# Row copies of x and the context made on the chip, and the first read produced turned, in the head of a two-layer Flamingo block

## The edit

- The packed tensor loses the row-major copies of x and ctx (together 256 KB of a core's 638 KB, which the page lists as transfers of 128, 274, 172 and 64 KB). Two head transfers remain, and the third is gone.
- TensorE turns x (for the statistics) and ctx (for its row copy and the centred copy) by identity matmuls; VectorE takes its statistics from the PSUM bank.
- The read is multiplied with the probabilities that carry the row gain, and comes out turned, added in PSUM to the centred x. The row gain is spread by a transpose. The row-major read is one 256-column matmul between chunks 0 and 1 of unit 0, added in PSUM to x, and the statistics of the first feed-forward norm are taken from it.
- The router's matmuls move from behind unit 1 to behind unit 0, ahead of the spread of the deviation; they use x without the deviation, which the logits' add multiplies in.
- The floor of the row sum and of the row maximum is a constant column in each tile; fewer empty matmuls; ScalarE's Gelu table is loaded after the copies of the turned x.

```diff
@@ -40,16 +40,15 @@
 PAIR_SLOTS, SPLIT_SLOTS, HID_SLOTS = 12, 6, 3
 
 
-X_T, CTX_T, X, MASK = 0, D, 2 * D, 3 * D
+X_T, CTX_T, MASK = 0, D, 2 * D
 GAINS = MASK + S // 4
-CTX = GAINS + 4
-GATE0 = CTX + D
+GATE0 = GAINS + 4
 GATE_B = GATE0 + KD * E0
 B1 = GATE_B + E0
 GATE1 = B1 + FIRST1 * CHUNKS
 PACK = GATE1 + KD * E1
 
-WARM_START, WARM_SCORE0, WARM_SOFTMAX0, WARM_NORM2 = 8, 2, 5, 2
+WARM_START, WARM_SOFTMAX0, WARM_NORM2 = 8, 1, 2
 
 
 ROUTE_STEP, TURN_STEP, B2_STEP = 1, 4, 6
...
+        ctx_rows = sb("ctx_rows", [P, D])
         gate_sb = [packed[:, GATE0:GATE_B].rearrange("p (k e) -> p k e", k=KD),
                    packed[:, GATE1:PACK].rearrange("p (k e) -> p k e", k=KD)]
         gate_b = packed[:, GATE_B:B1]
-        gains = packed[:, GAINS:CTX]
+        gains = packed[:, GAINS:GATE0]
         b2_sb = sb("b2_sb", [E0, D])
...
@@ -221,7 +223,6 @@
                     sp.dma_start(down_of(v), w_last).then_inc(pair_in[v % PAIR_SLOTS], 16)
 
             sp.dma_start(packed[:, X_T:CTX_T], pack[:, X_T:CTX_T]).then_inc(first_in, 16)
-            sp.dma_start(packed[:, CTX:GATE1], pack[:, CTX:GATE1]).then_inc(third_in, 16)
             sp.dma_start(up_of(0).rearrange("p k f -> p (k f)"), w_first).then_inc(first_up_in, 16)
             for v in range(FIRST1):
                 load_pair(v)
...
@@ -250,8 +251,7 @@
             pool.wait_ge(const_ready, 5)
             root(0)
             pool.wait_ge(rstd_ready, 1)
-            pool.tensor_scalar(minus_scale[:], rstd[:], -float(D) ** -0.5, None, ALU.mult).then_inc(scales_ready, 1)
-            pool.tensor_scalar(score_scale[:], rstd[:], float(D) ** -0.5, None, ALU.mult).then_inc(scales_ready, 1)
+            pool.tensor_scalar(score_scale[:], rstd[:], float(D) ** -0.5, None, ALU.mult).then_inc(scale_ready, 1)
             root(1)
             pool.wait_ge(shifted_ready, 1)
...
@@ -296,9 +296,15 @@
                             first_use(0, k)
                         m = nc.tensor.matmul(dst[:, c * S:(c + 1) * S], up_of(v)[:, k, c * P:(c + 1) * P],
                                              (xr_t if v == 0 else xt)[:, k, :], start=k == 0, stop=k == KD - 1)
-                    if v == 0 and c == 1:
-                        spread_deviation(1)
+                    if v == 0 and c == 0:
+
+                        pe.wait_ge(ctx_rows_ready, 1)
+                        nc.tensor.matmul(ps_o[1][:, 0:D], probs_g[:], ctx_rows[:], start=False, stop=True
+                                         ).then_inc(read0_done, 1)
                 m.then_inc(up_done, 1)
+                if v == 0:
+                    gate(0)
+                    spread_deviation(1)
 
             def up_shared_part(part):
                 pe.wait_ge(sh_up_in, 16)
@@ -361,7 +367,7 @@
             def gate(layer):
                 dst = (ps_m[:, 0:E0], ps_o[1][:, D:D + E1])[layer]
                 for k in range(KD):
-                    m = nc.tensor.matmul(dst, (xt, xc_t)[layer][:, k, :], gate_sb[layer][:, k, :], start=k == 0,
+                    m = nc.tensor.matmul(dst, (xr_t, xc_t)[layer][:, k, :], gate_sb[layer][:, k, :], start=k == 0,
                                          stop=k == KD - 1)
                 m.then_inc(logits_done, 1)
 
@@ -372,7 +378,11 @@
             for k in range(KD):
                 m = nc.tensor.matmul(ps_a[:, 0:S], mean_of[:], x_in_t[:, k, :], start=k == 0, stop=k == KD - 1)
             m.then_inc(mean_done, 1)
-            keep_warm(WARM_SCORE0)
+
+            for k in range(KD):
+                m = nc.tensor.matmul(ps_o[1][:, k * P:(k + 1) * P], x_in_t[:, k, :], ident[:], start=k == 0,
+                                     stop=k == KD - 1)
+            m.then_inc(rows_turned, 1)
             pe.wait_ge(second_in, 16)
             pe.wait_ge(xc_ready, 1)
             for k in range(KD):
@@ -381,21 +391,30 @@
             for k in range(KD):
                 m = nc.tensor.matmul(ps_m[:, 0:1], ctx_t[:, k, :], mean_of[:, 0:1], start=k == 0, stop=k == KD - 1)
             m.then_inc(ctx_mean_done, 1)
+            for k in range(KD):
+                m = nc.tensor.matmul(ps_a[:, k * P:(k + 1) * P], ctx_t[:, k, :], ident[:], start=k == 0,
+                                     stop=k == KD - 1)
+            m.then_inc(ctx_turned, 1)
+
+            for k in range(KD):
+                nc.tensor.matmul(ps_up[k][:, 0:S], ident[:], xc_t[:, k, :], start=True, stop=False)
+
+            pe.wait_ge(var_ready, 1)
+            for k in range(KD):
+                nc.tensor.matmul(ps_o[1][:, k * P:(k + 1) * P], x_in_t[:, k, :], ident[:], start=k == 0, stop=False)
             keep_warm(WARM_SOFTMAX0)
             pe.wait_ge(probs_ready, 1)
-            nc.tensor.transpose(ps_b[:, 0:S], probs[:], ident[:]).then_inc(probs_turned, 1)
-            pe.wait_ge(probs_t_ready, 1)
+            nc.tensor.transpose(ps_b[:, 0:S], probs[:, 0:S], ident[:]).then_inc(probs_turned, 1)
+            pe.wait_ge(gain_ready, 1)
+            pe.wait_ge(ctx_low_ready, 1)
+            nc.tensor.transpose(ps_m[:, 0:S], row_gain[:].broadcast_to([P, P]), ident[:]).then_inc(gain_spread, 1)
+            pe.wait_ge(probs_g_ready, 1)
             pe.wait_ge(ctx_c_ready, 1)
             for k in range(KD):
-                nc.tensor.matmul((ps_o[1], ps_a)[k][:, 0:P], probs_t[:], ctx_c[:, k * P:(k + 1) * P], start=True,
-                                 stop=True).then_inc(read0_done, 1)
-            nc.tensor.matmul(ps_m[:, 0:1], probs_t[:], ctx_low[:], start=True, stop=True).then_inc(read0_mean, 1)
-            for k in range(KD):
-                pe.wait_ge(x_ready, k + 1)
-                nc.tensor.transpose(ps_up[k][:, 0:S], xn[:, k * P:(k + 1) * P], ident[:]).then_inc(x_turned, 1)
+                nc.tensor.matmul(ps_up[k][:, 0:S], ctx_c[:, k * P:(k + 1) * P], probs_g[:], start=False, stop=True
+                                 ).then_inc(x_turned, 1)
             up(0)
             up(1)
-            gate(0)
             for v in range(2, FIRST1):
                 up(v)
                 if v == TURN_STEP:
@@ -421,7 +440,7 @@
             keep_warm(WARM_NORM2)
             for k in range(KD):
                 pe.wait_ge(xn_ready[k], 1)
-                nc.tensor.matmul(ps_turn[k][:, 0:D], xn[:, k * P:(k + 1) * P], ctx_sb, start=True, stop=True
+                nc.tensor.matmul(ps_turn[k][:, 0:D], xn[:, k * P:(k + 1) * P], ctx_rows[:], start=True, stop=True
                                  ).then_inc(score1_done, 1)
             pe.wait_ge(ctx_tg_ready, 1)
             pe.wait_ge(score1_ready, 1)
@@ -499,7 +518,7 @@
                 nc.scalar.activation(act_sb[:, at % 2, 0:chunks, :].rearrange("p c s -> p (c s)"), src, ACT.Silu
                                      ).then_inc(act_done, 1)
 
-            act.dma_start(packed[:, CTX_T:CTX], pack[:, CTX_T:CTX]).then_inc(second_in, 16)
+            act.dma_start(packed[:, CTX_T:GATE1], pack[:, CTX_T:GATE1]).then_inc(second_in, 16)
             act.dma_start(b2_sb[:], b2).then_inc(b2_in, 16)
             nc.scalar.preload_act_table(ACT.Exp)
             act.wait_ge(second_in, 16)
@@ -507,19 +526,19 @@
 
             act.wait_ge(ctx_mean_done, 1)
             nc.scalar.activation(ctx_low[:], ps_m[:, 0:1], ACT.Copy, scale=-1.0).then_inc(ctx_low_ready, 1)
+            act.wait_ge(ctx_low_ready, 1)
+            act.wait_ge(ctx_turned, 1)
+            nc.scalar.activation(ctx_c[:], ps_a[:, 0:D], ACT.Identity, bias=ctx_low[:]).then_inc(ctx_c_ready, 1)
             act.wait_ge(max_ready, 1)
-            act.wait_ge(scales_ready, 2)
-            nc.scalar.activation(probs[:], masked[:], ACT.Exp, bias=neg_max[:], scale=score_scale[:]
+            act.wait_ge(scale_ready, 1)
+            nc.scalar.activation(probs[:, 0:S], masked[:, 0:S], ACT.Exp, bias=neg_max[:], scale=score_scale[:]
                                  ).then_inc(probs_ready, 1)
-            act.wait_ge(ctx_low_ready, 1)
-            act.wait_ge(third_in, 16)
-            nc.scalar.activation(ctx_c[:], ctx_sb, ACT.Identity, bias=ctx_low[:]).then_inc(ctx_c_ready, 1)
             act.wait_ge(probs_turned, 1)
             nc.scalar.activation(probs_t[:], ps_b[:, 0:S], ACT.Copy).then_inc(probs_t_ready, 1)
-            nc.scalar.preload_act_table(ACT.Gelu_apprx_tanh)
             for k in range(KD):
                 act.wait_ge(x_turned, k + 1)
                 nc.scalar.activation(xr_t[:, k, :], ps_up[k][:, 0:S], ACT.Copy).then_inc(x_kept, 1)
+            nc.scalar.preload_act_table(ACT.Gelu_apprx_tanh)
             upper_weights(0)
             for v in range(FIRST1):
                 gelu(v)
@@ -612,7 +631,8 @@
 
             def shift0():
                 dve.wait_ge(logits_done, 1)
-                link(nc.vector.tensor_tensor(logits[:], ps_m[:, 0:E0], gate_b, ALU.add))
+                dve.wait_ge(rstd_ready, 2)
+                link(nc.vector.scalar_tensor_tensor(logits[:], ps_m[:, 0:E0], rstd[:], gate_b, ALU.mult, ALU.add))
                 link(nc.vector.tensor_reduce(row_max[:], logits[:], AX_X, ALU.max))
```

(80 more changed lines are left out.)

## The program it belongs to

```python
def reference(x, ctx, mask, g_xattn, g_ffn, ...):      # x, ctx: (8, 128, 256) float32
    # masked softmax attention over ctx; readout = softmax(LN(x) ctx^T / 16) ctx
    x = x + tanh(g_xattn[0]) * masked_attention(layernorm(x), ctx, mask)
    # 8 experts of width 1024, top 2: h = gelu(LN(x) w1 + b1); h w2 + b2, weighted
    x = x + tanh(g_ffn[0]) * moe_gelu(layernorm(x), gate_w, gate_b, w1, b1, w2, b2)
    # sigmoid scores over the feature axis
    x = x + tanh(g_xattn[1]) * sigmoid_attention(layernorm(x), ctx, ctx)
    # 64 experts of width 176, top 6, and a shared gated expert of width 352
    x = x + tanh(g_ffn[1]) * moe_silu(layernorm(x), ...)
    return x
```

## Where the time went without the edit

| | |
|---|---|
| time, median of 3 runs | 171.27 us (171.15 to 171.63) |
| time of the profiled execution | 151.48 us |
| its span, slowest core | 149.7 us (149.1 to 149.7 over the cores) |
| busy share of the span | PE 95%, PEld 91%, DVE 75%, ACT 62%, POOL 4% |
| granted TensorE clock | 1.000 on six cores, 0.989 on two |
| bytes moved, queue q1's share of 16 engines | 42.00 MB, 84.5% |

### One profiled run, no edit

One profiled execution on the slowest core, in us unless ns is written; L12 is line 12 of the kernel. 1 busy time (PEld: TensorE's weight loads), 2 busy tenths in 40 slices (PEclk: granted clock), 3 DMA queues, 4 the chain that ended last, 5 costly groups with the idle time before them and its releaser, 6 DMA issues.

```text
span 149.7 us, 2929 instructions; the slowest of 8 cores (149.1 to 149.7 us)
## 1 busy us (share of the span) xinstructions
PE 142.9 (95%) x1107; PEld 136.0 (91%) x1107; DVE 111.9 (75%) x199; ACT 92.9 (62%) x169; POOL 5.3 (4%) x16
## 2 busy tenths in 40 slices
PE   7979989999999999979999999999999999999992
PEld 8859889989999999867999999999999999999992
DVE  0477896778977887767589987776787776777862
ACT  3175856765777765567659877656677556776330
POOL 2201400000000000001100000000000000000000
DMA  5999999999999999999999999999999999600001
GB/s 130 210 301 296 346 341 337 324 328 350 306 331 339 352 320 303 328 355 333 315 328 363 326 324 341 328 346 355 315 346 337 337 333 358 198 2 0 4 0 35
DMA packets 6653, 42.00 MB, mean 281 GB/s; under 512 B 744, under 2 KB 1264, under 8 KB 1904
## 3 DMA queue, kind: packets, MB, share of 16 engines
q1 hardware_dynamic: 6480, 41.53, 84.5%
q10 hardware_dynamic: 160, 0.29, 0.7%
HBM read 41.69 MB, written 0.13 MB: 279 GB/s over the span
## 4 chain that ended last, share of the span: by engine, by line
PE 59%; DMA 30%; SPq 6%; DVE 1%; issue 1%; ACT 1%; DVEq 0%
PE ps_up L297 30%; DMA sh_down_sb<-in_w_sh_down 20%; PE ps_o L334 13%; DMA weights_sb<-in_w_pairs 11%; PE ps_o L336 7%; SPq L229 2%; SPq L228 2%; PE ps_up L309 2%; SPq L219 1%; PE ps_o L325 1%; PE ps_o L324 1%; PE ps_o L323 1%; PE ps_up L357 1%; DVE sh_split L597 1%; PE ps_m L437 1%
## 5 line engine op out<-in xcount | busy, mean ns | idle before, releaser
L297 PE MATMUL ps_up<-xt,weights_sb 128*128 128x128 f32 x592 | 72.0, 275 | 0.8 <-DMA weights_sb<-in_w_pairs 0.8
L297 PEld LDWEIGHTS ps_up<-xt,weights_sb 128*128 128x128 f32 x592 | 69.1, 192 | 1.9 <-ACT hid L488 0.6
L592 DVE TENSOR_TENSOR split<-weights_sb,split 128x1024 fp32r<-128x1024 f32 x38 | 46.2, 1219 | 4.2 <-ACT split L466 4.2
L466 ACT ACTIVATE split<-weights_sb 128x1024 fp32r<-128x1024 f32 x38 | 40.1, 1056 | 7.7 <-DMA weights_sb<-in_w_pairs 7.6
L334 PE MATMUL ps_o<-split,hid_hi 128*128 128x512 f32 x84 | 31.9, 413 | 0.0
L602 DVE TENSOR_TENSOR hid_lo<-hid,hid_hi 128x512 fp32r<-128x512 f32 (+1 forms) x38 | 26.0, 684 | 1.0 <-ACT hid_hi L476 0.5
L499 ACT ACTIVATE act_sb<-ps_up 128x512 f32<-128x512 f32 x21 | 12.5, 597 | 19.2 <-PE ps_up L297 19.2
L662 DVE TENSOR_TENSOR hid<-act_sb,comb_t 128x512 f32<-128x512 f32 x21 | 14.5, 691 | 12.7 <-ACT act_sb L499 12.7
L336 PE MATMUL ps_o<-split,hid_lo 128*128 128x256 f32 x84 | 23.5, 280 | 0.0
L488 ACT ACTIVATE hid<-ps_up,packed 128x128 f32<-128x128 f32 x60 | 17.1, 369 | 8.1 <-PE ps_up L297 8.1
L323 PE MATMUL ps_o<-split,hid_hi 128*128 128x256 f32 x68 | 20.5, 302 | 0.3 <-DVE packed L652 0.3
(11 more groups left out here) (149 smaller groups left out, 82.0 us busy)
## 6 DMA issues: line engine op xcount, KB each, us to landing
weights_sb<-in_w_pairs SPq DMA_DIRECT2D x37, 1024.0 KB, 27.3
sh_up_sb<-in_w_sh_up SPq DMA_DIRECT2D x1, 768.0 KB, 30.2
weights_sb<-in_w_first SPq DMA_DIRECT2D x1, 512.0 KB, 6.6
weights_sb<-in_w_last SPq DMA_DIRECT2D x1, 512.0 KB, 23.8
sh_down_sb<-in_w_sh_down SPq DMA_DIRECT2D x1, 384.0 KB, 29.2
packed<-in_pack ACTq DMA_DIRECT2D x1, 274.0 KB, 3.6
packed<-in_pack SPq DMA_DIRECT2D x1, 172.0 KB, 4.9
packed<-in_pack SPq DMA_DIRECT2D x1, 128.0 KB, 3.2
```

Source lines behind the costliest of these rows:

```text
L297: m = nc.tensor.matmul(dst[:, c * S:(c + 1) * S], up_of(v)[:, k, c * P:(c + 1) * P], (xr_t if v == 0 else xt)[:, k, :], start=k == 0, stop ...
L466: nc.scalar.activation(split[:, v % SPLIT_SLOTS, 0, :], down_of(v), ACT.Copy).then_inc(w_hi, 1)
L592: nc.vector.tensor_tensor(split[:, slot, 1, :], down_of(v), split[:, slot, 0, :].bitcast(F32), ALU.subtract).then_inc(w_lo, 1)
```

## Measured

The kernel now needs 11.5% less time.

| | before | after |
|---|---|---|
| time, median | 171.31 us (10 executions, 171.15 to 171.86) | 151.73 us (9 executions, 151.59 to 172.18) |
| ratio to before | 1 | 0.885 (95% interval 0.883 to 0.886) |
| time of the profiled execution | 151.48 us | 151.73 us |
| its span, slowest core | 149.7 us | 149.9 us |

The kernel is 19.6 us (11.4%) faster by its executions, while the two profiled executions differ by 0.25 us the other way. Both rows are right: the profiled execution of before is not of the kind that its timed executions are. One of the 9 executions of after, 172.18 us, was of the other kind, and one of before, the profiled one, was of this kind.

The account below looks back on a forecast made before the run. It took TensorE as nearly gap-free behind the head, passing on later unit starts unless a weight transfer sets them. Terms of +0.3 and -0.4 gave -0.1 us, hence 171.2 us, range 170.4 to 172.0.

Parts of the forecast that it names:

- a difference of -0.1 us: Whole kernel: unit 3 starting 0.3 us later and up to 0.4 us back at the first layer's end, summed to -0.1 us.
- Unit 0 0.15 us earlier: Head: residual adds and a transpose ahead of unit 0 go, smaller steps replace them; start at 10.75 instead of 10.90.
- The term that was put at nothing: Head: ScalarE makes the centred context ahead of the exponential; the prediction named this step but gave it no separate time.
- The hand-over to unit 1 at 14.1 us, the first down product at 18.2, unit 3 at 19.7: Unit 0 to unit 3: statistics wait for the row read; these starts against 12.87, 17.32 and 19.40, unit 3 0.3 us later.
- The wait for weights ahead of unit 3: Ahead of unit 3: a 0.41 us wait for weights, until 19.40, was to go, so that TensorE sets the start.
- the smaller pack: Weight stream: the pack shrinks by 0.26 MB, claimed as 0.8 us of the stream at the page's rate.
- The shared down weights 0.8 us earlier: End of the first layer: the shared down weights land 0.8 us earlier, so VectorE's split no longer delays the last expert's add.
- Up to 0.4 us back at the end of the layer: End of the first layer: the last expert's add, at 66.34 before, follows its product alone; up to 0.4 us regained.

## Afterwards

### Why the prediction was wrong

The main cause of the measured outcome is TensorE's clock. In the kernel before, the granted clock was cut to 0.81 in all 39 timed executions: on two to eight cores in each of the 29 whose cores are on record, and by their times in the other ten as well. A cut core takes 169 us where one at full clock takes 149 us. After the change the clock stayed full in 8 of 9 executions. In a profiled cut execution of the unchanged kernel before, the clock of the cut cores was 1.00 up to 15.5 us and 0.81 from 16.3 us to the end; TensorE's busy time was 163.5 us instead of 142.9 for the same 1107 matmuls, and the span 169.8 instead of 149.7. Those 20 us are the gap between the medians, 171.31 and 151.73 us. No step of the change makes the work shorter by any such amount: the two profiled executions at full clock differ by 0.2 us in the span of the slowest core, in the direction of slower, and by 0.1 us the other way in the mean over the cores.

The Trainium skill, TensorE: Matmul & The Clock Gate, section "Seeing it yourself", describes a peak-current limiter that takes a whole die to 13/16 of the clock, 81.2%, when three of its cores run dense matmuls, and holds it there while the load lasts. The level (0.81) and the holding agree with the trace here; "a whole die" does not: cores 0 and 1 were cut and cores 2 and 3 of the same die were not, and in 29 executions of the kernel before, 67 of 116 pairs of neighbouring cores (0 and 1, 2 and 3, and so on) were cut and never one core of a pair alone. By that page every one of these kernels would run cut, and the kernel after did not.

**The step that failed** is the one ahead of the sum. The prediction added a difference of -0.1 us, worked out from the profiled execution of before, to the median of 171.3 us, and had no term for the clock: it took the profiled execution as a picture of the timed ones, and the clock as the same in both kernels. The page before said otherwise in two numbers side by side: 151.48 us for the profiled execution, 171.27 us for the median, with spans near 149.7 us and clocks of 0.989 to 1.000. A gap of 20 us between executions of the same program is 80 times the 0.25 us by which the two kernels' profiled times differ, and should have been asked for first. The range of 170.4 to 172.0 us would have had to give the other level, near 151.5 us, a chance of its own. What the runs showed in place of the missing term is 20 us, the price of the 0.81.

The other steps can be judged by the two profiled executions at full clock, best by all eight cores, as the cores of one execution start unit 0 up to 1.4 us apart.

**Unit 0 0.15 us earlier** (by a shorter chain of small steps from softmax to the first matmul): missed. Its start is unchanged in the mean over the cores (10.97 for 11.00 us), but TensorE also began on x earlier there (4.35 for 4.51 us); from there to unit 0 it took 6.62 us for 6.49. One part came as forecast: from the exponential to unit 0 every core takes 2.97 us instead of 3.04, within 0.01. The term that was put at nothing is the centred context, which ScalarE now makes ahead of the exponential. VectorE has the negated row maximum ready at 7.91 us on the slowest core, but ScalarE is at the centred context from 7.96 on (0.47 us), and the exponential starts at 8.33. From the end of that VectorE step to the exponential it is 0.42 to 0.45 us on all eight cores, where it was 0.07 us before: up to 0.37 us lost. On that core the matmuls that turn x add to it: they took 1.06 us, since TensorE was not yet at its full rate, where on five of the eight cores they took 0.61 us. So the 0.40 us by which unit 0 is later on core 3 is in part a matter of which core is read.

**The hand-over to unit 1 at 14.1 us, the first down product at 18.2, unit 3 at 19.7**: the mechanism was right. Counted from the start of unit 0, which was forecast for 10.75, these are 3.35, 7.45 and 8.95 us; measured were 3.50, 7.41 and 8.91 us, within 0.02 us on every core. The wait for weights ahead of unit 3 did go: three of eight cores had it before (0.41 to 1.06 us), none after. But the reason given, the smaller pack, was wrong: with unused transfers of 256 KB put back it stayed away on all eight cores, and so it did in the kernel before, with its larger pack, when only the router and the spread were moved behind unit 0. A TensorE that comes later finds the weights landed.

**The shared down weights 0.8 us earlier**: by chance near, and not for the reason given. ScalarE took them up at 63.20 us in the mean over the cores, before at 64.19, although on the slowest core they landed at 64.50 for 64.52. With the 256 KB put back the mean was 63.16, and in the kernel before with only the router and the spread moved, 63.05. So the smaller pack brought nothing that shows here, and what made them late in the profiled execution of before is not known.

**Up to 0.4 us back at the end of the layer**: this is what most cores show. On six of eight the last expert's add came 54.84 to 54.85 us after unit 0, the same on each, so it followed its own product. Before, it began as VectorE's split of the shared weights ended on six of the eight cores; after, on the slowest core alone (66.32 for 66.34 us). In the mean over the cores the add came at 65.87 us for 66.07. The sum of -0.1 us is thus near what happened at full clock (between 0.2 us slower and 0.1 us faster), partly by luck: unit 0's gain did not come, and the earlier weights did not come from the smaller pack.

**Which part of the change keeps the clock up** is narrowed, not settled. Each of these was put back alone into the kernel after. With 256 KB of unused transfers in the head it took 151.73 us, 0 of 4 executions cut. With all of before's empty matmuls (on zeros, to keep TensorE busy in the head) 1 of 6 was cut. With the row read ahead of unit 0, the spread inside it and the router behind unit 1, so that TensorE does not pause ahead of unit 1, it took 151.74 us, 0 of 6 cut. So none of the three is needed by itself; whether two of them together are was not tried. In the kernel before, moving the router and the spread behind unit 0 left 3 of 5 cut, real operands in its seven later empty matmuls 4 of 6, both together 5 of 6. Each was uncut at times, where the unchanged kernel never was in 39, but these are few executions on three chips, and neither does what the change does. What is left is common to all forms of the kernel after: the matmuls that turn x and the context, the read made turned and added in PSUM, and the head's other small steps, alone or together. None of these was tried by itself.

Why a cut comes at all at some 16 to 19 us, and not later when TensorE is just as busy, is open too. There is a second way around it: with four to six fewer empty matmuls in the head of the kernel before, TensorE worked at half its rate on most cores up to 14 to 17 us, and none of ten executions was cut. That the half rate is what did it is not shown: in the kernel before with real operands and the moved router, two cores ran at 0.50 from 11 to 14 us and were cut at 19 us all the same.

### What to carry to other kernels

Compare the time of the profiled execution with the median before reading a line of the trace: where they differ by more than the change could bring, the profile shows another clock, and what is worth most is to learn which clock each core has in the timed executions. In a kernel bound by TensorE on all cores the first 20 us can decide a clock for the whole run: here 0.81 from 16 us on cost 20 us, where the changed head came 0.4 us later to unit 3 in the mean over the cores. Compare all cores of two executions, not the slowest of each: here the slowest cores alone showed 0.8 us for that 0.4, and a layer's end that had not moved where the mean had. Judge such a change by many timed executions with the clock of each core, and try a deliberate, harmless change of the head before tuning steps of a tenth of a microsecond.

### What the runs showed of the hardware

- The granted clock of TensorE has a third level, 0.81, beside 1.00 and 0.50. It came on once, at 15.7 to 16.2 us on the four cut cores of one profiled execution and at 19.0 to 19.5 us on the four of another, and stayed until the end.
- It comes in pairs of neighbouring cores: 67 of 116 pairs in the 29 recorded executions of before were cut, no pair divided. The other pairs of the same chip ran on at full clock with the same work (150.3 and 149.2 us beside 169.3 and 168.7 us).
- It is not a matter of how much TensorE does in all: the kernel after, with the same 38 units, ran at 1.00 to the end with TensorE busy 96% of the span.
- At 0.81 the matmuls of a dense stretch were fewer by 14% (297 for 345 in 40 us), not by 19%.
- With four empty matmuls fewer under the softmax the clock fell to 0.50 for almost 7 us on six of eight cores, and the kernel took 153.15 us. Busy time alone did not decide it: a core with TensorE busy 1.18 of the 2 us ahead fell, one with 1.04 did not. The unchanged kernel had a stretch of 3.4 us at 0.50 on two of eight cores.
- A recorded clock of 1.00 is no proof of the full rate: with six empty matmuls fewer, a core with 1.00 on record began 8 matmuls from 12 to 14 us, where a core at full rate began 21.
